# A GRU behind an LSTM: the order of TensorE, VectorE and ScalarE in the last 21 LSTM steps

## The diff under test

From iteration 83 on, all three engines follow another order. TensorE had: GRU state products R and Z, the LSTM's four state products, the GRU's C state product, the propagation where there is one, and the input products R, Z, C of the next GRU step. It now has: LSTM state products 1 and 2, the propagation of the *last* iteration's GRU step, LSTM state products 3 and 4, GRU state products R and Z, the next step's input products R and Z, the C state product, the next step's input product C. VectorE and ScalarE take the sums, gates and states in the matching order, ScalarE's copies of the kept products go behind the GRU's gates, and the loop has one more iteration for the last propagation.

```diff
+        def state_first(i):
+            return i + 1 >= FIRST_KEPT
+        def propagated_at(i):
+            return [g for g in gru_at(i - 1) if gru_prop(g) and state_first(i - 1)]
...
-            def gru_x_products(g):
+            def gru_x_products(g, gates=(R_, Z_, C_)):
                 pe.wait_ge(x1_ready, g + 1)
-                for gate, taken in ((R_, r_sum), (Z_, z_sum), (C_, c_sum)):
+                for gate in gates:
                     if g:
-                        pe.wait_ge(taken, g)
+                        pe.wait_ge((r_sum, z_sum, c_sum)[gate], g)
...
-            for i in range(STEPS):
+            for i in range(STEPS + 1):
+                if state_first(i):                      # TensorE
+                    for _ in lstm_at(i):
+                        lstm_h_products(i, (0, 1))
+                    for g in propagated_at(i):
+                        gru_p(g)
+                    for _ in lstm_at(i):
+                        lstm_h_products(i, (2, 3))
+                    for g in gru_at(i):
+                        gru_rz(g)
+                    for g in gru_at(i + 1):
+                        gru_x_products(g, (R_, Z_))
+                    for g in gru_at(i):
+                        gru_c(g)
+                    for g in gru_at(i + 1):
+                        gru_x_products(g, (C_,))
+                    continue
...
+                if state_first(i):                      # ScalarE
+                    for _ in lstm_at(i):
+                        lstm_gate(i, 0)
+                        lstm_gate(i, 1)
+                    for g in propagated_at(i):
+                        gru_p(g)
+                    for _ in lstm_at(i):
+                        lstm_gate(i, 2)
+                        lstm_gate(i, 3)
+                        lstm_cell(i)
+                    for g in gru_at(i):
+                        gru_gate(R_, g, r_sum, r_tanh, g + 1, back_half[:, 1:2])
+                        gru_gate(Z_, g, z_sum, z_tanh, g + 1, back_half[:, 1:2])
+                        gru_za(g)
+                    if lstm_kept(i + 1):
+                        put_back(i + 1)
+                    for g in gru_at(i):
+                        gru_gate(C_, g, c_sum, cand_tanh, g + 1, back[:, 1:2])
+                    continue
...
+                if state_first(i):                      # VectorE
+                    for _ in lstm_at(i):
+                        lstm_sum(i, 0)
+                        lstm_sum(i, 1)
+                    for g in propagated_at(i):
+                        gru_p_sum(g)
+                    for _ in lstm_at(i):
+                        lstm_u(i)
+                        lstm_sum(i, 2)
+                    for g in propagated_at(i):
+                        gru_propagate(g)
+                    for _ in lstm_at(i):
+                        lstm_sum(i, 3)
+                        lstm_v(i)
+                        lstm_cell(i)
+                    for g in gru_at(i):
+                        gru_sum(R_, r_mm, r_sum, g + 1, gru_rough(g))
+                    for _ in lstm_at(i):
+                        lstm_o(i)
+                    for g in gru_at(i):
+                        gru_sum(Z_, z_mm, z_sum, g + 1, gru_rough(g))
+                        gru_rh(g)
+                    for _ in lstm_at(i):
+                        lstm_state(i)
+                    for g in gru_at(i):
+                        gru_zc(g)
+                        gru_sum(C_, c_mm, c_sum, g + 1, gru_rough(g))
+                        gru_state(g)
+                    continue
```

More of the change, by code:

```diff
@@ L406, in lstm_x_products, with lstm_h_products @@
                     fast_product(g, lstm_x(g), x_parts[:, i % 2], True, lstm_keeps(i), lstm_rough(i)).then_inc(x_mm, 1)
-            def lstm_h_products(i):
+            def lstm_h_products(i, gates=range(4)):
                 pe.wait_ge(h_ready, i + 1)
-                for k, g in enumerate(LSTM_ORDER):
+                for k in gates:
+                    g = LSTM_ORDER[k]
                     if i == 0:
@@ L417, in lstm_h_products @@
                     fast_product(g, lstm_h(g), h_parts, lstm_keeps(i) or lstm_kept(i), True, lstm_rough(i)).then_inc(gate_mm, 1)
-            def gru_x_products(g):
+            def gru_x_products(g, gates=(R_, Z_, C_)):
                 pe.wait_ge(x1_ready, g + 1)
-                for gate, taken in ((R_, r_sum), (Z_, z_sum), (C_, c_sum)):
+                for gate in gates:
                     if g:
-                        pe.wait_ge(taken, g)
+                        pe.wait_ge((r_sum, z_sum, c_sum)[gate], g)
                     ins = fast_product(gru_bank(gate), gru_x(gate), x1_parts[:, g % 2], True, False, gru_rough(g))
-                ins.then_inc(x1_mm, 1)
+                if C_ in gates:
+                    ins.then_inc(x1_mm, 1)
             def gru_rz(g):
@@ L600, in gru_za, with gru_p @@
                 nc.scalar.activation(za[:], g_gates[:, Z_], ACT.Copy, scale=-0.5, bias=0.5).then_inc(za_made, 1)
-            for i in range(STEPS):
+            def gru_p(g):
+                gru_gate(P_, g, p_sum, p_tanh, g // CHUNK + 1, back[:, 1:2])
+            for i in range(STEPS + 1):
+                if state_first(i):
[17 more added lines that the diff above has]
+                    continue
                 for g in gru_at(i):
@@ L614, in _ @@
                         take(i, 3)
-                    if lstm_kept(i + 1):
-                        put_back(i + 1)
                 for g in gru_at(i):
@@ L619, in _ @@
                     if gru_prop(g):
-                        gru_gate(P_, g, p_sum, p_tanh, g // CHUNK + 1, back[:, 1:2])
+                        gru_p(g)
                 if i in SPLIT_STEPS:
@@ L1025, in gru_state, with gru_p_sum @@
                     v.tensor_tensor(lo, state, hi, ALU.subtract).then_inc(g_ready, 1)
+            def gru_p_sum(g):
+                gru_sum(P_, p_mm, p_sum, g // CHUNK + 1, gru_rough(g))
             def gru_propagate(g):
@@ L1029, in gru_propagate @@
                 hi, lo = prop_parts[:, :, 0, :], prop_parts[:, :, 1, :]
-                gru_sum(P_, p_mm, p_sum, k + 1, gru_rough(g))
                 dve.wait_ge(p_tanh, k + 1)
```

## The computation

```python
def lstm_step(carry, xw_t):                 # layer 0, D = H = 512
    prev_h, prev_c = carry
    a = xw_t + prev_h @ Wh                  # 512 x 2048
    i, f, o = (jax.nn.sigmoid(a[:, n*H:(n+1)*H]) for n in range(3))
    g = jnp.tanh(a[:, 3*H:])
    next_c = f * prev_c + i * g
    next_h = o * jnp.tanh(next_c)
    return (next_h, next_c), next_h

def gru_step(h, inp):                       # layer 1, CHUNK_SIZE = 4
    x_t, prop = inp
    comb = jnp.concatenate([x_t, h], axis=-1)
    z = jax.nn.sigmoid(comb @ Wz + bz)
    r = jax.nn.sigmoid(comb @ Wr + br)
    comb2 = jnp.concatenate([x_t, r * h], axis=-1)
    h_cand = jnp.tanh(comb2 @ Wh + bh)
    h_new = (1.0 - z) * h + z * h_cand
    h_next = jnp.where(prop, jnp.tanh(h_new @ Wp + bp), h_new)   # every 4th step
    return h_next, h_new

x = x + lstm(x, cond, ...)                  # x is 2 x 2048 x 512
x = x + gru(x, cond, ...)
```

## Baseline

| quantity | before |
|---|---|
| median of 3 runs | 1284.45 us (1279.84 to 1285.23) |
| the profiled execution's own time | 1281.79 us |
| its span (slowest core) | 1280.0 us |
| TensorE matmul busy | 1123.1 us (88%) |
| VectorE busy | 874.8 us (68%) |
| ScalarE busy | 394.1 us (31%) |
| GpSimd busy | 267.8 us (21%) |
| TensorE busy in 1220 to 1260 us | 33.82 of 40 us, granted clock 0.96 |
| TensorE busy in 900 to 1000 us | 99.18 of 100 us, granted clock 1.00 |

### Profiler output for the unedited kernel

The page is one execution under the profiler, slowest core; times in us unless marked ns, Lnnn a source line. Parts: engine busy times, 40 slices in busy tenths (PEclk is TensorE's granted clock), DMA queues, the critical chain, the costliest instruction groups (busy, mean ns, idle before and its releaser), DMA issues.

```text
span 1280.0 us, 81115 instructions; the slowest of 8 cores (1273.6 to 1280.0 us)
## 1 busy us (share of the span) xinstructions
PE 1123.1 (88%) x37908; PEld 1110.7 (87%) x37908; DVE 874.8 (68%) x2307; ACT 394.1 (31%) x1070; POOL 267.8 (21%) x623
## 2 busy tenths in 40 slices
PE   0056589999999999999999999999999989888985
PEld 0056589999999999999999999999999989888985
DVE  4998778887777756656566566565655667677665
ACT  0244543332323222222222232222322234333332
POOL 0000012111111212222222223222232222222221
PEclk9975579999999999999999999999999989999998
DMA  9900000000000100000000000000000011101100
GB/s 292 331 3 3 3 4 29 29 29 21 29 21 21 46 5 4 13 13 4 13 5 13 12 5 13 5 13 13 4 13 4 12 37 29 37 28 36 30 12 13
DMA packets 11000, 39.89 MB, mean 31 GB/s; under 512 B 1440, under 2 KB 1440, under 8 KB 8608
## 3 DMA queue, kind: packets, MB, share of 16 engines
q1 hardware_dynamic: 10656, 34.63, 8.1%
HBM read 25.18 MB, written 9.44 MB: 27 GB/s over the span
## 4 chain that ended last, share of the span: by engine, by line
PE 76%; DVE 17%; ACT 3%; issue 3%; DMA 1%; DVEq 0%; SPq 0%
PE ps L392 76%; DVE arena L884 3%; DVE piece_max L834 3%; DVE pre L910 1%; DMA xs<-in_x 1%; ACT arena L557 1%; ACT gates L561 1%; DVE fresh L1013 1%; DVE cell L946 1%; DVE g_pre L910 1%; DVE g_parts L1023 1%; DVE v_ L941 1%; DVE largest L857 1%; DVE o_scaled L950 1%; DVE h_lstm L975 1%
## 5 line engine op out<-in xcount | busy, mean ns | idle before, releaser
L392 PE MATMUL ps<-x_parts,arena 128*128 128x64 f16 (+1 forms) x17344 | 530.6, 192 | 37.2 <-DVE pre L910 23.3
L392 PEld LDWEIGHTS ps<-x_parts,arena 128*128 128x128 f16 x17344 | 516.8, 99 | 41.2 <-issue 35.6
L392 PE MATMUL ps<-h_parts,arena 128*128 128x64 f16 (+1 forms) x12032 | 367.8, 192 | 21.8 <-DVE h_parts L960 9.5
L392 PEld LDWEIGHTS ps<-h_parts,arena 128*128 128x128 f16 x12032 | 356.0, 99 | 25.4 <-DVE h_parts L960 11.1
L910 DVE TENSOR_REDUCE g_pre<-ps 128x128 f32<-128x384 f32 (+1 forms) x286 | 153.2, 537 | 271.9 <-PE ps L392 271.7
L910 DVE TENSOR_REDUCE pre<-ps 128x128 f32<-128x384 f32 (+1 forms) x416 | 216.4, 527 | 50.7 <-PE ps L392 49.3
L561 ACT ACTIVATE g_gates<-g_pre,back_half 128x128 f32<-128x128 f32 x176 | 70.6, 402 | 497.3 <-DVE g_pre L910 497.3
L561 ACT ACTIVATE gates<-pre,back_half 128x128 f32<-128x128 f32 x312 | 125.4, 402 | 177.2 <-DVE pre L910 177.2
L392 PE MATMUL ps<-g_parts,arena 128*128 128x64 f16 (+1 forms) x4592 | 150.1, 193 | 31.7 <-DVE g_parts L1025 30.6
L392 PEld LDWEIGHTS ps<-g_parts,arena 128*128 128x128 f16 x4592 | 140.9, 98 | 34.8 <-DVE g_parts L1025 33.4
L392 PE MATMUL ps<-rh_parts,arena 128*128 128x64 f16 (+1 forms) x2624 | 90.6, 192 | 3.1 <-DVE rh_parts L1002 2.8
(11 more groups left out here) (102 smaller groups left out, 838.2 us busy)
## 6 DMA issues: line engine op xcount, KB each, us to landing
arena<-in_weights SPq DMA_DIRECT2D x15, 1024.0 KB, 34.1
kept_store<-kept SPq DMA_DIRECT2D x20, 256.0 KB, 2.3
kept<-kept_store SPq DMA_DIRECT2D x20, 256.0 KB, 2.8
xs<-in_x SPq DMA_DIRECT2D x1, 4096.0 KB, 16.2
out<-y SPq DMA_DIRECT2D x16, 256.0 KB, 2.1
h_raw<-in_h SPq DMA_DIRECT2D x1, 2.0 KB, 1.8
bias_raw<-in_biases SPq DMA_DIRECT2D x1, 16.0 KB, 3.0
```

The costliest lines, as they stand in the source:

```text
L392: ins = mm(slots(b)[:, 1:1 + parts, m, :], part(piece, w)[:, n * D + m * P:n * D + (m + 1) * P], state[:, n, 0:parts, :], start=first and ...
```

## On the chip

Change in run time: -0.92%.

The changed kernel takes 1269.23 us (median of 5 runs, 1268.53 to 1271.62) where the kernel before takes 1280.96 us beside it (5 runs, 1279.84 to 1285.23). The ratio is 0.9908, with a 95% interval of 0.9893 to 0.9922: 11.7 us, or 0.9%, faster.

What follows compares the result with a forecast made beforehand. TensorE bounds the 21 iterations (239.1 us), the rest being idle time and a lowered clock. 12 us from gaps plus 6.6 us of clock make about 19 us: 1284.45 less 19 is 1265.5 us, range 1258 to 1275.

Steps and rivals of the forecast that it cites:

- main cause: Five propagation steps: TensorE's 3.5 us idle gap between C product and propagation closes by putting other products ahead of the propagation.
- new wait: Each of 21 steps: C input product, behind C state product in the same bank, waits about 0.8 us for its sum.
- old wait of 0.8 us: Each ordinary step: TensorE idles about 0.8 us ahead of the GRU's R product; the new wait replaces it.
- idle term: Five propagation steps: gaps of 3.6 us become 1.2 us each, 12 us gained.
- clock term: Propagation steps: the granted clock's four falls after the five gaps, costing about 6.6 us together, are won back.
- The rivals: VectorE reaching the gated state 1.5 us late per step, 1297 us (slower: 0.05); new 0.8 us waits lowering clock, near 1272.
- The fear that VectorE would come late: VectorE, serving both recurrences, reaches gated state 1.5 us later in 21 steps: 31 us lost, 1297 us; slower by over 0.5%: 0.05.
- The short waits of 0.74 us: TensorE's new waits, forecast as 0.8 us, lower the clock like the old gaps: only 12 us remain, near 1272; no chance given.

## Review

### Why the prediction was right in direction and too high in its gain

The kernel became 11.7 us faster because TensorE's 3.5 us gap ahead of each of five propagations closed, and the lowered clock that followed most of these gaps went with it. It did not become faster than that because the new order brought a wait of 0.74 us into each of 21 steps.

The prediction forecast 1265.5 us by a gain of 19 us (12 from idle time, 6.6 from the clock), inside a range of 1258 to 1275; measured were 1269.2 us and a gain of 11.7. The time came out nearer than the gain for a reason that is luck: the forecast counted from 1284.45 us, the median of three runs of the kernel before, and with two runs more that median is 1280.96. So 3.5 of the 7.3 us by which the gain was too high do not show in the time.

**The main cause held.** TensorE bounds the last 21 LSTM iterations, and before the change it stood idle in five of them for 3.5 us between the GRU's C product and the propagation, which needs the GRU state that the C product leads to. Taking the propagation an iteration later, between LSTM products that need neither, closes that gap: a propagation step falls from 13.90 to 11.64 us at full clock. With the propagation alone put back into its own iteration, the gap came back (2.44 us), the 21 iterations took 233.5 us instead of 224.1, and the ratio to the kernel before rose from 0.991 to 0.998. (Lengths of the 21 iterations are means of the eight cores.) Of the 13.5 us that the change takes from the 21 iterations, 9.5 hang on the propagation's place. The other 4.1 (by rounding) come with the rest of the new order, which no run took apart further. By the traces it shortens the way from the C product's start to the finished GRU state from 4.50 us (1179.50 to 1184.00 in the trace before) to 3.47, since the candidate's tanh no longer stands behind ScalarE's copies of kept products (0.57 us there, 0.03 now) and VectorE's fresh and g_parts, the two steps behind the tanh, no longer run while GpSimd works. The rows of the kernel before are these (the C sum ends at 1181.25, the state at 1184.00), and those of the changed kernel stand with its profile:

```profile
1180.70 0.55 DVE L910 TENSOR_REDUCE g_pre<-ps 128x128 f32<-128x384 f32 x1
...
1181.82 0.40 ACT L561 ACTIVATE g_gates<-g_pre,back 128x128 f32<-128x128 f32 x1
...
1183.71 0.29 DVE L1025 TENSOR_TENSOR g_parts<-h,g_parts 128x128 f16<-128x128 f32 x1
```

**The new wait held.** The prediction said that the C input product, right behind the C product in the same bank, would wait about 0.8 us for its sum in each of 21 steps and so replace the old wait of 0.8 us ahead of the GRU's R product. It waits 0.74 by the trace, 15.6 us in all, and an ordinary step is no shorter than before. With this product alone moved behind the next iteration's first two LSTM products, the ordinary step fell from 10.26 to 9.36 us, the 21 iterations by 16.3 us more and the ratio to 0.979. So the order that the change chose spends more on this wait than the whole change gains.

**The idle term was a little high.** The gaps were to give 12 us, each falling from 3.6 us to 1.2; a propagation step gained 2.26 us instead of 2.4, 11.3 over five. The old and the new 0.8 us do not quite cancel either: they are 0.67 and 0.74 us by the trace, and the ordinary step of 10.18 us became 10.26, 16 times, or 1.4 us back. At the edges 1.3 us more were left out of the sum: 0.7 inside the 21 iterations, since the first R product without an LSTM step beside it now waits 0.60 us for the GRU state beyond the 21 new waits, and 0.6 behind them, where the stretch to the last matmul grew from 18.8 to 19.4 us.

**The clock term was mis-sized.** 6.6 us was read from one core, the slowest of the profiled run, where four of five gaps were followed by a lowered clock; on that core and one other it was 6.6 or 6.7, and on the other six 3.0 to 5.8, the mean being 5.0 over the propagation and the input products behind it. In whole steps, ordinary ones included, the mean loss was 5.2 us before, all but nothing of it in ordinary steps, and 0.9 after, so 4.3 were given back. The 0.9 us are new and were not foreseen: they are short stops and delays of TensorE at full clock for which the profile shows no wait, and their cause was not pursued. That the falls would end was right: 26 of the 40 gaps of the eight cores were followed by one before, and none after.

So the mean of the cores adds up: 11.3 - 1.4 + 4.3 - 0.7 is 13.5 us inside the 21 iterations, and less 0.6 behind them 12.9 us. On the slowest cores of the two profiled runs it is 14.9 less 1.0 less 2.1, since the slowest core after the change entered the stretch at 1018.55 us and that before at 1016.45, through iterations whose order is the same in both: 11.7 us. This last part was not in the sum. It is a difference between cores: the mean of the eight entered the stretch 1.3 us earlier after the change. When both kernels were run again (4 and 7 runs), the mean of the eight cores fell by 12.9 us and the slowest core's span by 11.5 on average, so it is not settled that this part is chance; its cause stays open.

**The rivals fell.** The fear that VectorE would come late with two recurrences to serve did not come true: the gated state was ready 3.35 us after the R product's start, where 3.4 was estimated, and the C product started 0.41 us after that. The short waits of 0.74 us did not lower the clock: it stayed at 1.00 through all 21 iterations on every core.

### What to carry to other kernels

When a product needs the result of the one ahead of it on the same engine, look for work of another recurrence to put between them, and then look at both of its sides: the work ahead covers the way to it, the work behind covers the way from it, and both count. With the propagation behind all four LSTM products, and so nothing behind it, the 21 iterations took 8.9 us more; with it ahead of all four they took 3.2 us more. A product that refills a bank should not stand right behind the one that filled it, since the wait for the sum (0.74 us here, 0.9 us of the step's length) is then paid in every step; two LSTM products in between were worth more (16.3 us) than the whole change (13.5 us of the same stretch). A cost that comes and goes, such as the clock's, is to be read on all cores before it enters a sum.

### What the runs showed of the hardware

The granted clock fell after some idle stretches of TensorE and not after others of the same length. Ahead of each fall in the 21 iterations TensorE had been idle. Each kernel has 40 propagation steps on the eight cores, and the falls behind their longest gap were these: in the kernel before (3.5 to 3.6 us idle ahead of the propagation) 26 of 40; with the propagation back in its own iteration (2.4 to 2.8 us) 19 of 40; with it behind all four LSTM products (1.85 us ahead of R) 10 of 40; with it ahead of all four (0.6 to 1.0 us) 1 of 40; in the changed kernel (waits of 0.3 and 0.74 us) none. In the kernel before, where the clock fell, the block of 128 products behind the gap took 4.9 to 6.3 us instead of 3.74, between the pace of 2.4 GHz and that of 1.2 GHz, as each fall covered part of it.

VectorE's product of zc and the candidate (fresh) took 0.50 us in each of the 16 steps between 1060 and 1240 us before, and 0.29 in each of 17 after, with the same operands:

```profile
L1013 DVE TENSOR_TENSOR fresh<-zc,g_gates x16: 495/500/502, 1061.7 to 1228.3; 128x128 f32<-128x128 f32 x16
```

```profile
L1059 DVE TENSOR_TENSOR fresh<-zc,g_gates x17: 291/291/293, 1060.5 to 1231.3; 128x128 f32<-128x128 f32 x17
```

The first row is of the kernel before, the second of the changed one (shortest, median and longest in ns). Before, GpSimd's sum for the GRU's input (xs) ran at the same time; after, GpSimd's work on x_parts was done 0.3 us ahead, at 1113.13 against 1113.45:

```profile
1182.11 0.56 POOL L702 TENSOR_TENSOR xs<-h_lstm,xs 128x128 f32<-128x128 f32 x1 [4.20 <-DVE h_parts L976]
1182.32 0.50 DVE L1013 TENSOR_TENSOR fresh<-zc,g_gates 128x128 f32<-128x128 f32 x1
```

```profile
1112.70 0.43 POOL L730 TENSOR_TENSOR x_parts<-xs,x_parts 128x128 f16<-128x128 f32 x1
...
1113.45 0.29 DVE L1059 TENSOR_TENSOR fresh<-zc,g_gates 128x128 f32<-128x128 f32 x1 [0.54 <-ACT g_gates L587]
```

The Trainium skill, SBUF — State Buffer, section "Who interferes with whom", says that a VectorE tensor_tensor with both inputs in SBUF contends with GpSimd's reads. The two traces agree, though no run changed this overlap alone.
